# Feed-forward of a graph network layer: five blocks over single tiles become one block over groups of four

## The chip, the cores and the metric

The kernel runs on one core of one Trainium2 chip. The metric is the time of one execution on the device in microseconds (us); lower is better.

## The reference

3125 nodes with 128 features pass through four graph layers. The change touches only the end of the last one and the norm that closes the whole:

```python
rst = ft2.reshape(feat.shape) + feat          # attention's result: `mixed` in the kernel
rst = layer_norm(rst, ln1_g, ln1_b)
h = rst @ W1 + b1                             # 128 -> 512
h = jnp.where(h >= 0, h, prelu_a * h)         # one slope for each of the 512 columns
ffn = h @ W2 + b2                             # 512 -> 128
rst = layer_norm(rst + ffn, ln1_g, ln1_b)
...
x = _layernorm(x + rst, axis=-1)              # the output; x is `node` in the kernel
```

All of this is float32.

## The kernel before

The nodes are padded to 25 tiles of 128. `node` and `mixed` are [128, 25*128] in SBUF: a node is a partition, its features are 128 neighbouring columns of its tile. Everything ahead of `feed_forward` (building edge counts, four aggregations, attention) fills the first 3097.5 us and is left as it is. `feed_forward` then runs a row of blocks. The engines meet at the end of each block, SyncE clears the block's semaphores, and only then does the next block begin:

1. SyncE loads gain, shift, `up`, `down`, the biases and the slopes; VectorE takes `bn_stats` of the 25 tiles of `mixed` (L1884).
2. `normalise` "f1" (L700 to L738): VectorE makes mean and variance in seven small instructions, ScalarE takes the root, VectorE the reciprocal; then VectorE subtracts and multiplies over tiles 0 to 13 in two large instructions, and ScalarE does tiles 14 to 24 one by one (L738).
3. The main block (L1900 to L2003): VectorE multiplies all tiles by the gain and adds the shift (L1909, L1913). Then, tile by tile: ScalarE copies the tile to `staged` (L1987), TensorE transposes it (L1950), ScalarE copies the transposition out of PSUM (L1991), TensorE multiplies by the four chunks of `up` (L696 is the helper `matmul`), ScalarE adds the bias (L1994, four), VectorE makes the part below zero times the slope (L1919, four) and joins it to the part above (L1923), TensorE multiplies by `down` and adds its bias as a product with a row of ones (L696 again), VectorE adds the residual (L1933) and takes `bn_stats` (L1935). The order of TensorE's queue is written out: transposition of tile k+1, `up` of tile k+1, `down` of tile k.
4. `normalise` "f2", as "f1".
5. VectorE applies gain and shift, adds to `node` and takes `bn_stats`, five tiles at a time (L2015 to L2019).
6. `normalise` "f3" on `node`.
7. SyncE stores `node` (L2028, L2030) and waits for it.

A float32 product takes two MATMUL and two LDWEIGHTS instructions; a float32 transposition takes one of each. `Steps.done` puts a wait on an instruction of the engine's own.

## Time and profile before

| | |
|---|---|
| three runs, median (lowest to highest) | 3250.16 us (3248.83 to 3252.35) |
| the profiled execution, its time | 3254.94 us |
| span of that execution, first to last instruction | 3253.2 us |
| `feed_forward`, from the end of attention to the end of the span | 3097.5 to 3253.2: 155.7 us |
| busy over the whole span | DVE 2563.2 us (79%), PE 2516.1 us (77%), ACT 1135.5 us (35%) |
| mean granted clock of TensorE | 0.827 of full speed |

The profile is of one execution, taken on the chip. PE is TensorE's products, PEld its weight loads, DVE is VectorE, ACT ScalarE, POOL GpSimd, SP SyncE. A start time counts from the first instruction of the span. Matmuls are pipelined and their ends are modelled, so that spacing from start to start says more of TensorE than durations do.

### The profile page before, as it was taken

What the parts mean: (1) busy time and instruction counts of PE and PEld (TensorE: products, weight loads), DVE (VectorE), ACT (ScalarE), POOL (GpSimd) and SP (SyncE); (2) the same over time, 40 slices, a digit from 0 to 9 for tenths busy, and PEclk for the clock granted to TensorE, in tenths of its full rate; (3) what the DMA queues carried; (4) which work ended last, traced back from release to release, by engine and by line L of the source; (5) the groups of instructions that cost most, each with busy time, mean ns of one, the idle gap of its engine ahead of it and who ended that gap; (6) DMA issues with size and microseconds to landing.
All of it is one profiled execution on the core that took longest, in us unless ns stands there. A gap on an engine that the chain in (4) does not pass through costs nothing. (4 is left out here: it accounts for less than half of the span.)

```text
span 3253.2 us, 48177 instructions
## 1 busy us (share of the span) xinstructions
PE 2516.1 (77%) x16094; PEld 1165.0 (36%) x16094; DVE 2563.2 (79%) x5295; ACT 1135.5 (35%) x1704; POOL 92.0 (3%) x27
## 2 busy tenths in 40 slices
PE   0113777769989799996499999999889899899953
PEld 0111334434434344443122222222144444444542
DVE  8788999993166433326499999999989999999966
ACT  0001555540032100002111111111178888888832
POOL 5002000000000000002000000000000000000000
PEclk9998999999989799997555555555589999999976
DMA  0000000009300100001800000000021111111000
GB/s 21 0 0 0 1 1 1 1 10 228 69 1 1 41 1 1 21 1 37 125 21 29 30 30 20 30 30 20 1 43 32 28 25 32 31 32 24 20 8 20
DMA packets 183061, 86.98 MB, mean 27 GB/s; under 512 B 168090, under 2 KB 177104, under 8 KB 182376
## 3 DMA queue, kind: packets, MB, share of 16 engines
q1 hardware_dynamic: 181976, 81.48, 10.9%
q10 hardware_dynamic: 912, 3.08, 0.5%
q8 instruction: 123, 2.02, 0.3%
q14 instruction: 50, 0.41, 0.0%
HBM read 50.83 MB, written 23.73 MB: 23 GB/s over the span
## 5 line engine op out<-in xcount | busy, mean ns | idle before, releaser
L1548 DVE CUSTOM_DVE_ANT_0 mixed<-sm_psum,barred 128x800 f32<-128x800 f32 x800 | 731.0, 988 | 18.7 <-PE sm_psum L696 14.1
L1777 DVE SCALAR_TENSOR_TENSOR weights<-weights,at_column 128x2048 f32<-128x2048 f32 (+1 forms) x325 | 692.4, 2199 | 23.6 <-DMA at_column<-edge_counts 15.8
L696 PE MATMUL sm_psum<-keys,queries 96*128 96x512 bf16 x1600 | 659.1, 530 | 58.3 <-DVE partial L1548 34.6
L1760 ACT ACTIVATE weights<-at_psum 128x1024 f32<-128x1024 f32 x625 | 607.1, 1022 | 117.7 <-PE at_psum L696 113.3
L696 PE MATMUL at_psum<-weights,values 128*17 128x256 f32 (+1 forms) x5200 | 340.6, 380 | 39.8 <-DVE weights L1777 38.1
L696 PE MATMUL at_psum<-queries,keys 99*128 (+2 forms) x2600 | 342.0, 276 | 22.9 <-issue 11.9
L1525 ACT ACTIVATE barred<-sm_psum,big 128x512 bf16<-128x512 f32 (+1 forms) x175 | 111.8, 641 | 658.3 <-PE sm_psum L696 658.1
L696 PE MATMUL aggregated<-dense,p_parts 128*128 128x512 f16 (+1 forms) x1575 | 325.2, 363 | 9.9 <-DVE p_parts L1189 5.2
L646 DVE TENSOR_SCALAR wide<-across,feat 128x512 f16<-128x512 f16 (+3 forms) x1432 | 323.5, 296 | 0.0
L696 PE MATMUL count_psum<-wide,node 128*128 128x512 f16 (+3 forms) x1432 | 257.5, 300 | 71.3 <-DVE wide L646 67.9
L696 PEld LDWEIGHTS sm_psum<-keys,queries 96*128 (+1 forms) x1600 | 123.8, 116 | 492.8 <-DVE partial L1548 424.1
L696 PEld LDWEIGHTS at_psum<-queries,keys 99*128 99x128 bf16 x2600 | 226.4, 99 | 181.3 <-ACT weights L1760 117.0
L691 ACT ACTIVATE dense<-count_psum 128x512 f32 x358 | 213.9, 597 | 219.5 <-PE count_psum L696 195.1
L696 PE MATMUL aggregated<-dense,l_parts 128*128 128x512 f16 (+1 forms) x1050 | 215.1, 361 | 32.2 <-DVE l_parts L853 30.9
L696 PEld LDWEIGHTS aggregated<-dense,p_parts 128*128 128x128 bf16 x1575 | 149.4, 99 | 170.0 <-issue 8.8
L1178 DVE SCALAR_TENSOR_TENSOR p_full<-b_p,prop_scale,p_rows 128x128 f32<-128x128 f32 x75 | 26.3, 351 | 226.9 <-ACT p_rows L1168 226.9
L348 PE MATMUL sort_psum<-shape_consts,node 128*128 128x128 f32 x112 | 27.5, 428 | 211.7 <-DVE node L269 211.7
L696 PEld LDWEIGHTS count_psum<-wide,node 128*128 128x128 f16 x1432 | 129.5, 96 | 166.3 <-issue 72.0
L696 PEld LDWEIGHTS at_psum<-weights,values 128*17 128x17 f32 x5200 | 120.1, 98 | 184.3 <-DVE weights L1777 101.7
L1168 ACT ACTIVATE p_rows<-aggregated,prop_scale 128x128 f32<-128x128 f32 x75 | 27.6, 368 | 350.7 <-PE aggregated L696 350.7
L696 PEld LDWEIGHTS aggregated<-dense,l_parts 128*128 128x128 bf16 x1050 | 95.4, 99 | 144.3 <-DVE l_parts L853 31.3
L696 PE MATMUL sm_psum<-sm_eye,sm_column 128*128 128x128 f16 x625 | 102.5, 314 | 44.1 <-DVE big L1536 43.3
(282 smaller groups left out, 1960.4 us busy)
## 6 DMA issues: line engine op xcount, KB each, us to landing
edge_counts<-dense SPq DMA_DIRECT2D x25, 800.0 KB, 9.4
sm_column<-edge_counts SPq DMA_DIRECT2D x25, 800.0 KB, 4.4
at_column<-edge_counts SPq DMA_DIRECT2D x25, 416.0 KB, 4.2
at_column<-edge_counts SPq DMA_DIRECT2D x25, 384.0 KB, 4.7
keys<-parts SPq DMA_DIRECT2D x48, 100.0 KB, 5.9
queries<-parts ACTq DMA_DIRECT2D x24, 100.0 KB, 6.6
queries<-parts SPq DMA_DIRECT2D x24, 100.0 KB, 4.0
node<-in_x SPq DMA_DIRECT2D x5, 320.0 KB, 4.9
```

Of the source, the lines that this page charges most:

```text
L348: ins = pe.transpose(psum[:, first + g, b * 128:(b + 1) * 128], halves[:, now, at:at + 128], eye)
L646: dve.tensor_scalar(wide[w % WIDE][j][:, :], across[:, 0:(W - j) * 128], stream[:, k:k + 1], None, ALU.is_equal).then_inc(wide_set, 1)
L691: act.activation(dense[:, bass.ds(starting[w % AT_ONCE], W * 128)], psum[:, w % BANKS, :], ACT.Copy).then_inc(moved, 1)
L696: return pe.matmul(out, lhs_t, rhs, start=start, stop=stop, skip_group_check=True)
L1168: act.activation(rows[:, t % ROWS, :], projection, ACT.Copy, scale=prop_scale[:, t % TILES:t % TILES + 1]).then_inc(rows_set, 1)
L1178: dve.scalar_tensor_tensor(out=whole, in0=b_p[:, layer, :], scalar=prop_scale[:, j:j + 1], in1=rows[:, t % ROWS, :], op0=ALU.mult, op1=ALU ...
L1525: act.activation(barred[:, s, 4 * g * TP:4 * g * TP + w], turn_place(g)[:, 0:w], ACT.Relu, bias=big[:, 0:1], scale=-BIG).then_inc(mask_set, 1)
L1548: dve.tensor_tensor_reduce(lowered[:, n % 2, 0:w], buffer(n)[:, 0:w], barred[:, s, c * W:c * W + w], 1.0, -FMAX, ALU.subtract, ALU.max, pa ...
L1760: act.activation(to, scores_at(u, units, wide), ACT.Exp, scale=SCORE_SCALE).then_inc(exp_set, 1)
L1777: dve.scalar_tensor_tensor(out=of, in0=of, scalar=FMAX, in1=edges, op0=ALU.min, op1=ALU.mult).then_inc(weighted, 1)
```

## The change

`feed_forward` alone is rewritten; the blocks become one, with no meeting of the engines inside it.

- Tiles go in groups of four (six groups and one of a single tile). `up` is applied with 512 columns at a time, a PSUM bank for each of its four chunks.
- ScalarE no longer adds the bias alone: from each bank it writes `above` = relu(h + b) and `below` = relu(-h - b), two instructions of 512 columns. VectorE joins them: hidden = below * (-slope) + above, one instruction for each chunk.
- The norms with gain and shift are two `scalar_tensor_tensor` instructions for each tile, on VectorE (`normal`), into a `staged` that holds all tiles; the copy to `staged` on ScalarE is gone.
- The first and the last norm are made in two halves, tiles 0 to 15 and 16 to 24.
- GpSimd adds the shift to all of `node` in one instruction (128 partitions, 3200 float32) once the loads have landed; VectorE waits for it before the norm that is added to `node`.
- In the last norm ScalarE does tiles 0 to 15, VectorE 16 to 24; the store goes out in three transfers, the first after tiles 0 to 15.
- All 18 semaphores of the function are cleared once, at its end. Loops are written out.

The lines added, cut:

```diff
@@ feed_forward @@
+    GROUPS = [(g, min(4, TILES - g)) for g in range(0, TILES, 4)]
+    LAST = len(GROUPS) - 1
+    SPLIT = 16
+    EARLY = SPLIT // 4
...
+        NORMS = [(0, 0, SPLIT), (0, SPLIT, TILES), (1, 0, TILES), (2, 0, SPLIT), (2, SPLIT, TILES)]
+        block = ctx.enter_context(nc.Block())
...
+            whole = (TILES - 1) * TP
+            sp.wait_ge(front_set, SPLIT)
+            sp.dma_start(out[0:SPLIT * TP, :].rearrange("(t p) d -> p t d", p=TP),
+                         node[:, 0:SPLIT * D].rearrange("p (t d) -> p t d", d=D)).then_inc(stored, 16)
+            sp.wait_ge(rest_set, TILES - SPLIT)
+            sp.dma_start(out[SPLIT * TP:whole, :].rearrange("(t p) d -> p t d", p=TP),
+                         node[:, SPLIT * D:(TILES - 1) * D].rearrange("p (t d) -> p t d", d=D)).then_inc(stored, 16)
+            sp.dma_start(out[whole:REAL_N, :], node[0:REAL_N - whole, (TILES - 1) * D:TILES * D]
+                         ).then_inc(stored, 16)
+            sp.wait_ge(stored, 48)
...
+            pool.wait_ge(loaded, LOADED)
+            every = node[:, :].rearrange("p (t d) -> p t d", d=D)
+            pool.tensor_tensor(every, every, shift[:, :].unsqueeze(1).broadcast_to([TP, TILES, D]),
+                               ALU.add).then_inc(shifted, 1)
...
+            def spread_of(k, lo, hi):
+                mean, inverse, squared, variance, minus = moments(k, lo, hi)
+                of = stats[:, k, lo:hi, :]
+                step.done(dve.tensor_tensor(inverse, of[:, :, 1], of[:, :, 4], ALU.subtract))
+                dve.tensor_tensor(mean, of[:, :, 1], of[:, :, 4], ALU.add)
+                dve.tensor_tensor(variance, of[:, :, 2], of[:, :, 5], ALU.add)
+                step.done(dve.scalar_tensor_tensor(out=squared, in0=inverse, scalar=0.25, in1=inverse,
+                                                   op0=ALU.mult, op1=ALU.mult))
+                step.done(dve.scalar_tensor_tensor(out=inverse, in0=variance, scalar=1.0 / D, in1=squared,
+                                                   op0=ALU.mult, op1=ALU.add))
+                dve.tensor_scalar(variance, inverse, EPS, None, ALU.add).then_inc(variance_set, 1)
+                step.done(dve.tensor_scalar(mean, mean, 0.5, None, ALU.mult))
+            def root_of(k, lo, hi):
+                mean, inverse, squared, variance, minus = moments(k, lo, hi)
+                dve.wait_ge(root_set, NORMS.index((k, lo, hi)) + 1)
+                step.done(dve.reciprocal(inverse, squared))
+            def normal(k, of, to, more, g):
+                first, n = GROUPS[g]
+                for u in range(n):
+                    i = first + u
+                    ins = dve.scalar_tensor_tensor(out=centred[:, g % 2, u, :], in0=tile(of, i, D), scalar=rstd[:, k, 0, i:i + 1],
+                                                   in1=gain[:, :], op0=ALU.subtract, op1=ALU.mult)
+                step.done(ins)
+                for u in range(n):
+                    i = first + u
+                    ins = dve.scalar_tensor_tensor(out=tile(to, i, D), in0=centred[:, g % 2, u, :], scalar=rstd[:, k, 1, i:i + 1],
+                                                   in1=shift[:, :] if more is None else tile(more, i, D),
+                                                   op0=ALU.mult, op1=ALU.add)
+                return ins
+            def enter(g):
+                if g >= 2:
+                    dve.wait_ge(staged_set, g - 1)
+                normal(0, mixed, staged, None, g).then_inc(staged_set, 1)
+            def prelu(g):
+                n = GROUPS[g][1] * TP
+                if g >= 2:
+                    dve.wait_ge(down_done, g - 1)
+                for c in range(CH):
+                    dve.wait_ge(halves_set, CH * g + c + 1)
+                    dve.scalar_tensor_tensor(out=hidden[:, g % 2, c, 0:n], in0=below[:, g % 2, c, 0:n],
+                                             scalar=less_slope[:, c:c + 1], in1=above[:, g % 2, c, 0:n],
+                                             op0=ALU.mult, op1=ALU.add).then_inc(hidden_set, 1)
+            def leave(g):
+                first, n = GROUPS[g]
+                dve.wait_ge(down_done, g + 1)
+                dve.tensor_tensor(tiles_of(mixed, g), tiles_of(staged, g), down_at(g, n), ALU.add).then_inc(added, 1)
+            def weigh_up(g):
+                first, n = GROUPS[g]
+                dve.wait_ge(added, g + 1)
+                for u in range(n):
+                    ins = measure(1, mixed, first + u)
+                return ins
+            for i in range(SPLIT):
+                ins = measure(0, mixed, i)
+            step.done(ins)
+            spread_of(0, 0, SPLIT)
+            dve.wait_ge(loaded, LOADED)
+            dve.tensor_scalar(less_bias[:, :], up_bias[:, :], -1.0, None, ALU.mult).then_inc(biases_set, 1)
+            dve.tensor_scalar(less_slope[:, :], slope[:, :], -1.0, None, ALU.mult)
+            root_of(0, 0, SPLIT)
+            enter(0)
+            enter(1)
+            for i in range(SPLIT, TILES):
+                ins = measure(0, mixed, i)
+            step.done(ins)
+            spread_of(0, SPLIT, TILES)
+            root_of(0, SPLIT, TILES)
+            for g in range(LAST + 1):
+                prelu(g)
+                if g + 2 <= LAST:
+                    enter(g + 2)
+                if g:
+                    leave(g - 1)
+                    if g >= 2:
+                        weigh_up(g - 2)
+            weigh_up(LAST - 1)
+            leave(LAST)
+            step.done(weigh_up(LAST))
+            spread_of(1, 0, TILES)
+            root_of(1, 0, TILES)
+            dve.wait_ge(shifted, 1)
+            def third(lo, hi):
+                for g in range(lo // 4, -(-hi // 4)):
+                    first, n = GROUPS[g]
+                    step.done(normal(1, mixed, node, node, g))
+                    for u in range(n):
+                        ins = measure(2, node, first + u)
+                step.done(ins)
+                spread_of(2, lo, hi)
+                root_of(2, lo, hi)
+            third(0, SPLIT)
+            mean, inverse, squared, variance, minus = moments(2, 0, SPLIT)
+            dve.scalar_tensor_tensor(out=minus, in0=mean, scalar=-1.0, in1=inverse, op0=ALU.mult,
+                                     op1=ALU.mult).then_inc(shift_set, 1)
+            third(SPLIT, TILES)
+            for i in range(SPLIT, TILES):
+                dve.tensor_scalar(tile(node, i, D), tile(node, i, D), rstd[:, 2, 0, i:i + 1], rstd[:, 2, 1, i:i + 1],
+                                  ALU.subtract, ALU.mult).then_inc(rest_set, 1)
...
+        def _(pe):
+            def turn(g):
+                first, n = GROUPS[g]
+                pe.wait_ge(staged_set, g + 1)
+                if g >= 2:
+                    pe.wait_ge(column_set, g - 1)
+                for u in range(n):
+                    ins = pe.transpose(turn_at(g, n)[:, u * TP:(u + 1) * TP], tile(staged, first + u, D), eye[:, :])
+                ins.then_inc(turned, 1)
+            def rise(g):
+                first, n = GROUPS[g]
+                pe.wait_ge(column_set, g + 1)
+                for c in range(CH):
+                    if g:
+                        pe.wait_ge(halves_set, CH * (g - 1) + c + 1)
+                    matmul(pe, up_at(c, n), up[:, c * 128:(c + 1) * 128], column[:, g % 2, 0:n * TP], True,
+                           True).then_inc(up_done, 1)
+            def fall(g):
+                first, n = GROUPS[g]
+                if g >= 2:
+                    pe.wait_ge(added, g - 1)
+                matmul(pe, down_at(g, n), ones[0:1, 0:TP], down_bias[:, 0:n, :].rearrange("p t d -> p (t d)"), True, False)
+                pe.wait_ge(hidden_set, CH * (g + 1))
+                for u in range(n):
                     for c in range(CH):
+                        ins = matmul(pe, down_at(g, n)[:, u * D:(u + 1) * D], hidden[:, g % 2, c, u * TP:(u + 1) * TP],
+                                     down[:, c, :], False, True)
+                ins.then_inc(down_done, 1)
+            pe.wait_ge(loaded, LOADED)
+            turn(0)
+            rise(0)
+            for g in range(LAST + 1):
+                if g < LAST:
+                    turn(g + 1)
+                    rise(g + 1)
+                fall(g)
...
+            def both(g):
+                first, n = GROUPS[g]
+                act.wait_ge(turned, g + 1)
+                if g >= 2:
+                    act.wait_ge(up_done, CH * (g - 1))
+                act.activation(column[:, g % 2, 0:n * TP], turn_at(g, n), ACT.Copy).then_inc(column_set, 1)
+                for c in range(CH):
+                    act.wait_ge(up_done, CH * g + c + 1)
+                    if g >= 2:
+                        act.wait_ge(hidden_set, CH * (g - 2) + c + 1)
+                    act.activation(above[:, g % 2, c, 0:n * TP], up_at(c, n), ACT.Relu, bias=up_bias[:, c:c + 1])
+                    act.activation(below[:, g % 2, c, 0:n * TP], up_at(c, n), ACT.Relu, bias=less_bias[:, c:c + 1],
+                                   scale=-1.0).then_inc(halves_set, 1)
+            root(0)
+            root(1)
+            act.wait_ge(biases_set, 1)
+            for g in range(LAST + 1):
+                both(g)
+            root(2)
+            root(3)
+            act.wait_ge(shift_set, 1)
+            for i in range(SPLIT):
+                if i == SPLIT // 2:
+                    root(4)
+                act.activation(tile(node, i, D), tile(node, i, D), ACT.Identity, bias=rstd[:, 2, 4, i:i + 1],
+                               scale=rstd[:, 2, 1, i:i + 1]).then_inc(front_set, 1)
...
```

## Rows read from the trace of the kernel before

**Rows 1.** Windows, stages of feed_forward: length, then busy us of each engine
```profile
3106.50:3115.30 8.80, 0.00 (x0) 0.00 (x0) 5.43 (x12) 5.81 (x13) 0.00 (x0) 0.50 0.00 0
...
3122.80:3202.80 80.00, 71.36 (x475) 61.14 (x475) 51.50 (x175) 37.90 (x150) 0.00 (x0) 0.95 0.00 1
...
3212.90:3234.00 21.10, 0.00 (x0) 0.00 (x0) 18.46 (x40) 0.00 (x0) 0.00 (x0) 0.50 0.00 0
...
3243.30:3253.20 9.90, 0.00 (x0) 0.00 (x0) 0.00 (x0) 0.00 (x0) 0.00 (x0) 0.50 0.57 162
```

**Rows 2.** Timeline, first block and first norm: start, us, instruction
```profile
3099.16 1.26 DVE L1884 BATCH_NORM_STATS2 ff_stats<-mixed  x5 [1.64 <-PEq L214]
3101.47 0.50 SPq L1877 DMA_DIRECT2D slope<-in_prelu_a  x1
...
3107.62 0.18 DVE L719 TENSOR_SCALAR ff_rstd<-ff_rstd 128x25 f32<-128x25 f32 x1
...
3109.65 0.31 DVE L727 RECIPROCAL ff_rstd<-ff_rstd 128x25 f32<-128x25 f32 x1
```

**Rows 3.** Waits of SyncE, 3098 to 3108 us
```profile
SPq L1866 <- DMA slope<-in_prelu_a: 3.8, 1, 3.8
```

**Rows 4.** Timeline, TensorE: the first transposition and `up`, at the low clock
```profile
3123.13 0.47 PE L1950 MATMUL ff_psum<-eye,ff_staged 128*128 128x128 f32 x1 [26.71 <-ACT ff_staged L1987]
...
3124.16 1.78 PEld L696 LDWEIGHTS ff_psum<-ff_column,up 128*128 128x128 f32 x8
```

**Rows 5.** Timeline, TensorE's weight loads over one tile, steady state
```profile
3187.94 0.14 PEld L1950 LDWEIGHTS ff_psum<-eye,ff_staged 128*128 128x128 f32 x1 [0.35 <-ACT ff_staged L1987]
...
3188.07 0.97 PEld L696 LDWEIGHTS ff_psum<-ff_column,up 128*128 128x128 f32 x8
...
3189.15 0.97 PEld L696 LDWEIGHTS ff_psum<-down,hidden 128*128 128x128 f32 x8
...
3190.24 0.29 PEld L696 LDWEIGHTS ff_psum<-down_bias,ones 1*128 1x128 f32 x2
...
3190.88 0.14 PEld L1950 LDWEIGHTS ff_psum<-eye,ff_staged 128*128 128x128 f32 x1 [0.36 <-ACT ff_staged L1987]
```

**Rows 6.** Windows, projections of attention: float32 products of 512 columns from idle
```profile
1519.30:1524.00 4.70, 4.67 (x9) 2.54 (x10) 0.82 (x1) 0.79 (x2) 4.64 (x2) 0.53 0.76 273
1524.00:1532.00 8.00, 7.71 (x28) 4.08 (x26) 6.93 (x9) 7.04 (x11) 8.00 (x1) 1.00 0.11 46
```

**Rows 7.** Timeline there, weight loads: a 512-column product, then 512, 128, 128
```profile
1525.22 0.19 PEld L696 LDWEIGHTS ph_psum<-mixed,w_heads 128*128 128x128 f32 x1 [0.24 <-issue]
...
1525.65 0.41 PEld L696 LDWEIGHTS ph_psum<-mixed,w_heads 128*128 128x128 f32 x3 [0.24 <-issue]
```

**Rows 8.** Groups by shape: busy us, mean ns of one, idle before
```profile
L1525 ACT ACTIVATE barred<-sm_psum,big 128x512 bf16<-128x512 f32 x150 | 102.7, 687 | 595.0 <-PE sm_psum L696 594.7
L1923 DVE SCALAR_TENSOR_TENSOR hidden<-ff_biased,below 128x512 f32<-128x512 f32 x25 | 17.3, 693 | 0.9
```

**Rows 9.** Timeline, VectorE: an instruction with a scalar for each partition, and the next
```profile
1049.65 0.34 DVE L1070 SCALAR_TENSOR_TENSOR c_biased<-aggregated,gcn_scale,b_c 128x128 f32<-128x128 f32 x1
1049.90 0.28 DVE L1059 SCALAR_TENSOR_TENSOR node<-c_biased,node 128x128 f32<-128x128 f32 x1
```

**Rows 10.** Timeline, last norm: ScalarE's eleven tiles
```profile
3238.26 4.34 ACT L738 ACTIVATE node<-node,ff_rstd 128x128 f32<-128x128 f32 x11 [2.15 <-DVE ff_rstd L728]
```

**Rows 11.** Timeline, attention's projections: a GpSimd instruction and VectorE under it
```profile
1519.80 21.43 POOL L1425 MEMSET keys<- 3x25600 bf16 x1
...
1525.39 0.81 DVE L1403 TENSOR_TENSOR parts<-rest,parts 128x640 bf16<-128x640 f32 x1
```

**Rows 12.** Timeline, last `bn_stats` of the tiles and what follows it
```profile
3202.50 0.29 DVE L1935 BATCH_NORM_STATS2 ff_stats<-mixed 128x6 f32<-128x128 f32 x1
3203.96 0.20 DVE L711 TENSOR_TENSOR ff_rstd<-ff_stats 128x25 f32<-128x25 f32 x1 [1.16 <-PEq L214]
...
3234.57 0.20 DVE L711 TENSOR_TENSOR ff_rstd<-ff_stats 128x25 f32<-128x25 f32 x1 [0.63 <-PEq L214]
```

More of the change, by code:

```diff
@@ L2004, in feed_forward @@
-        normalise(nc, "f2", mixed, stats, rstd)
-        with ExitStack() as inner:
-            step_sem, = sems(inner, nc, "last_step")
-            block = inner.enter_context(nc.Block())
-            @block.vector
-            def _(dve):
-                step = Steps(dve, step_sem)
-                with dve.Fori(0, TURNS) as t:
-                    step.loop(t, 3)
-                    step.done(dve.tensor_tensor(gained[:, :, :], tiles_of(mixed, t), each_tile(gain), ALU.mult))
-                    step.done(dve.tensor_tensor(staged[:, :, :], gained[:, :, :], each_tile(shift), ALU.add))
-                    step.done(dve.tensor_tensor(tiles_of(node, t), tiles_of(node, t), staged[:, :, :], ALU.add))
-                    for u in range(UN):
-                        dve.bn_stats(stats[:, bass.ds(t * UN + u, 1), :], tile(node, t * UN + u, D))
-                    step.end(TURNS)
@@ new lines, in feed_forward @@
+        down_bias = sb("down_bias", [1, 4, D], F32)
+        centred = sb("centred", [TP, 2, 4, D], F32)
+        staged = sb("ff_staged", [TP, N], F32)
+        column = sb("ff_column", [D, 2, MMW], F32)
+        above = sb("above_zero", [128, 2, CH, MMW], F32)
+        below = sb("below_zero", [128, 2, CH, MMW], F32)
+        hidden = sb("hidden", [128, 2, CH, MMW], F32)
+        psum = ctx.enter_context(nc.psum_tensor("ff_psum", [128, 4096], F32))
+        (loaded, biases_set, step_sem, variance_set, root_set, shift_set, shifted, staged_set, turned, column_set, up_done,
+         halves_set, hidden_set, down_done, added, front_set, rest_set, stored) = sems(
+            ctx, nc, *[f"ff_{n}" for n in (
+                "loaded", "biases_set", "step", "variance_set", "root_set", "shift_set", "shifted", "staged_set", "turned",
+                "column_set", "up_done", "halves_set", "hidden_set", "down_done", "added", "front_set", "rest_set", "stored")])
@@ new lines, in feed_forward, with turn_at, up_at @@
+        loads = [(gain[:, :], ln_g.unsqueeze(0).broadcast_to([TP, D])),
+                 (shift[:, :], ln_b.unsqueeze(0).broadcast_to([TP, D])), (up[:, :], w1),
+                 (down[:, :, :], w2.rearrange("(c p) n -> p c n", p=128)),
+                 (down_bias[:, :, :], b2.unsqueeze(0).unsqueeze(0).broadcast_to([1, 4, D]))]
+        LOADED = 16 * (len(loads) + 2)
+        def turn_at(g, n):
+            return psum[:, g % 2 * MMW:g % 2 * MMW + n * TP]
+        def up_at(c, n):
+            return psum[:, (2 + c) * MMW:(2 + c) * MMW + n * TP]
@@ new lines, in _, with root @@
+        @block.scalar
+        def _(act):
+            def root(norm):
+                k, lo, hi = NORMS[norm]
+                mean, inverse, squared, variance, minus = moments(k, lo, hi)
+                act.wait_ge(variance_set, norm + 1)
+                act.activation(squared, variance, ACT.Sqrt).then_inc(root_set, 1)
+            def both(g):
+                first, n = GROUPS[g]
+                act.wait_ge(turned, g + 1)
[22 more added lines that the diff above has]
+                               scale=rstd[:, 2, 1, i:i + 1]).then_inc(front_set, 1)
```

177 lines of the change are left out of this document (26 added, 151 removed).

## The prediction

> **What bounds the kernel now.** I read the page first (VectorE busy 79% of the span, TensorE 77%), and then dropped these shares, because they are those of the 3097.5 us ahead of `feed_forward`, which stay. The stretch that changes is 155.7 us. The windows by stage [rows 1] show that it is a chain, with a different bound in each link. In the first norm VectorE and ScalarE share the work and TensorE has none. In the 80 us of tiles TensorE is busy for 71.4 and VectorE for 51.5. In the 21.1 us before the last norm VectorE is alone, and in the last 9.9 us nobody computes: the store runs.
>
> The timeline of one tile [rows 5] shows what the 80 us are. A tile takes 3190.88 - 3187.94 = 2.94 us. TensorE's sequence in it is: transposition 0.13, `up` 1.08 (eight instructions in 0.97, 0.121 each), `down` 1.09, bias 0.29, and 0.35 idle for `staged` from ScalarE. So TensorE's queue sets the pace, and a shorter tile needs less TensorE work or less idle time, not less work on VectorE. Ahead of the tiles TensorE waits 26.7 us for its first operand [rows 4].
>
> **The change part by part.** I follow the new program on the clock of the old trace, from 3099.16, where `bn_stats` begins [rows 2]; the same attention block ends ahead of it.
>
> *Start.* The loads land at 3101.47 + 0.50 + 3.8 = 3105.8 [rows 2, 3]; the same seven transfers go out (the down bias four times as wide, 2 KB). Sixteen `bn_stats` at 1.26/5 = 0.25 each, the small instructions of the norm and the root (3106.5 to 3107.8, and 0.25 for ScalarE) end at 3104.7, so this is hidden behind the loads. After them: two tiny `tensor_scalar` and the reciprocal (0.31 [rows 2]), 0.6 in all, 3106.4. Then `enter(0)`: eight `scalar_tensor_tensor` with a scalar for each partition. One lasts 0.34 and the next starts 0.25 after it [rows 9]; with one wait in the middle that is 1.1 + 1.0 = 2.1. TensorE starts its first transposition at 3108.6 instead of 3123.13: **-14.5 us**. What went is the gain and shift pass over all tiles (7.5 us), the two large passes, and three meetings of the engines.
>
> *First rise.* Four transpositions at the low clock take some 1.1 (the first 0.47 [rows 4]). Then comes a wait that is easy to miss. ScalarE's queue has root(1) in front of its first copy, and root(1) needs the variance of tiles 16 to 24, which VectorE makes after `enter(1)` (2.1), nine `bn_stats` (2.2) and the small instructions (1.1): 3108.5 + 5.4 = 3113.9, root 0.25, copy 0.6. Behind root(1) on ScalarE stand the copy and both halves of group 0, and for the copy waits TensorE: its `up` begins at 3114.85. A product instruction of 512 columns takes 0.43 at full clock (1525.22 to 1525.65, a load each [rows 7]) and 0.85 at half. The nearest row is the same form of product after idle: 4.7 us at 0.53 of the clock (the lower level, 1.2 GHz), then 1.00 (2.4 GHz) [rows 6]. So 5.5 of the eight instructions at 0.85 and 2.5 at 0.43: 5.8 us, to 3120.7. The bound above is all eight slow, 6.8.
>
> *One group.* Transpositions 4 x 0.13 = 0.5; then an idle wait, as `rise` needs the copy: the last transposition's tail 0.2, ScalarE's copy of 512 columns 0.6, semaphores 0.1. `rise` is 8 x 0.43 = 3.44, where 4 tiles took 4.3. `fall` is a bias product of 512 columns 0.86 and 32 instructions at 0.121, 3.88: 4.74. Sum 9.6 us for four tiles, against 4 x 2.94 = 11.8. ScalarE in a group: the copy and eight halves at 0.6 (0.687 alone, less the overlap of neighbours [rows 8]), 5.4. VectorE: four joins at 0.65, `enter` 2.1, the residual 0.7, `bn_stats` 0.95: 6.4 [rows 8, 9]. Both lie under TensorE's 9.6; if that cover were gone, 6.4 would be the floor. `fall(g)` needs `hidden` of its own group, which is ready before the previous `fall` ends, so no wait there.
>
> *The loop.* From 3120.7 ScalarE ends the halves of group 0 at 3122.25 and copies `column(1)` behind them: `rise(1)` starts at 3122.95, `fall(0)` ends at 3131.1. Four periods give 3169.5. The last group is one tile: turn and copy 0.8, rise 0.97, `fall(5)` 4.74, `fall(6)` 1.25: 3177.3. VectorE has `leave(5)` 0.7, eight `bn_stats` 1.9, the last tile 0.6 from 3176.1 on: 3179.3. From the first transposition to here 70.7 us; before 3202.79 - 3123.13 = 79.7 [rows 4, 12]: **-9.0 us**.
>
> *To the last variance.* The norm's small part 1.7 (1.1 + root 0.25 + reciprocal 0.34). A group of the second norm with the addition to `node`: 1.1 + 1.1 + four `bn_stats` 0.95 = 3.16. Four groups 12.65, small part 1.7 and 0.2 for `minus`, groups 4 to 6 7.3, wait and small part 1.2: last variance at 3204.05. That is 24.75 us. Before, from 3202.79 to the last variance (3234.57 + 1.3 = 3235.86 [rows 12]) it was 33.1: **-8.3 us**.
>
> *Last norm and store.* Root(4) 0.25 stands in ScalarE's queue ahead of tiles 8 to 15, though these don't need it: eight tiles at 4.34/11 = 0.39 [rows 10] from 3204.3 end at 3207.5, and SyncE's queue has the first transfer ahead of the two others, so VectorE's nine tiles (done at 3206.8) cost nothing. The store begins at 3207.6. From the last variance 3.55 us, before 3243.31 - 3235.86 = 7.45: **-3.9 us**. The store moves the same bytes, 9.9 us [rows 1], in three transfers. Eighteen semaphores are cleared at the end: blocks that ended with eleven and with one left VectorE idle for 1.16 and 0.63 [rows 12], 0.05 for each, so **+0.9 us**.
>
> Sum: -14.5 - 9.0 - 8.3 - 3.9 + 0.9 = -34.8 us; span 3253.2 to 3218.4. The profiled execution took 3254.94, 4.8 above the median, so the sum is laid on the median: 3250.16 - 34.8 = 3215.4. I say 3216.
>
> *GpSimd's addition* is costed at nothing here: VectorE needs it 75 us after it starts. No row shows GpSimd reading SBUF. The nearest is its memset [rows 11]: under it VectorE's `tensor_tensor` of 640 float32 took 0.81 us, no more than elsewhere, which speaks for no cost. That memset only writes, so the other end stays open; it is the first rival.
>
> **The rivals.**
>
> *GpSimd's one instruction holds VectorE up.* It and VectorE wake from the same semaphore at 3105.8; VectorE's first instruction with two SBUF tensors comes 0.6 later. If the two engines share a way into SBUF for the length of an instruction, `enter(0)` waits for all of the addition. Its length by the row: the memset took 21.43/25600 = 0.84 ns for an element [rows 11]; 3200 elements once through is 2.7 us, with two reads and a write taken one after the other 8.0; I take twice through, 5.4. Everything to TensorE's first product hangs on `enter(0)`, and nothing later catches up as TensorE paces the loop: +2.1 to +7.4, as taken +4.8, thus 3220. It decides as soon as GpSimd gets to SBUF within 0.6 us; later, in the loop, VectorE's slack of 3.2 us in each period would swallow most. For it: the two start together. Against: the memset's row.
> The Trainium skill ("SBUF — State Buffer", section "SBUF: two separate sides") says that VectorE with two SBUF inputs and GpSimd reading SBUF take turns, with whole instructions. The page "GPSIMD Engine Reference", section 3.1, has 4497 ns for an addition of 2048 float32, an estimate of 7.0 us for 3200; by it the time would be 3222. No row here shows it.
>
> *TensorE's clock stays at the lower level* (the other side: slower). `rise` would be 6.8 in place of 3.44, `fall` 1.7 + 32 x 0.22 (1.78/8 [rows 4]) = 8.8 instead of 4.74, a period 17.7 in place of 9.6. Over four periods +32, over the rest +15: 3216 + 47 = 3263, slower than before. It decides if the clock is low in more than four of the periods (34.8/8.1). Against it: in the old loop the clock was 0.95 in the mean with TensorE idle for 0.35 in 2.94, and products of 512 columns ran at 1.00 [rows 1, 6]. The new idle stretch is 0.9 in 9.6. Hardly likely.
>
> *VectorE or ScalarE paces the loop.* If waits between the queues made a period of 11 in place of 9.6, +1.4 x 5.5 = +8: 3224. For it: VectorE does `prelu`, `enter`, `leave` in a fixed order, and `leave` waits for `fall`. Against: 3 us of slack.
>
> *The start is shorter.* If the clock rises while ScalarE is waiting for root(1), or neighbours overlap more: -6, 3210.
>
> **How the numbers follow.** Forecast (3211 to 3219, from the clock's bounds, 1.0, and 0.1 us either way at some 30 hand-overs) 0.46; GpSimd's hold 0.37; pacing 0.08; shorter start 0.06; low clock 0.03. The range reaches from the shorter start to both prices of the hold, 3209 to 3224. A measurement of this kernel tells 0.2% (6.5 us) from no change. All cases but the low clock are faster by more than that: faster 0.96, same 0.01, slower 0.03.
>
> **What would show it.** In the new profile: first transposition about 9.4 us after the first `bn_stats`; TensorE idle for 5 us behind it with ScalarE at root(1); a period of 9.6 us from transposition to transposition at clock 1.00; no gap before `fall`; ScalarE idle before tile 8 of the last norm until the last variance; the store 108.4 us after the first `bn_stats`. A gap on VectorE of 2 to 7 us between the reciprocal and the first `centred`, ending with GpSimd's instruction, would prove the first rival. A period over 10.5, or a clock under 0.9, would prove me wrong in the loop.

## The result, and the profile after

| | before | after |
|---|---|---|
| median (lowest to highest) | 3249.49 us (3246.69 to 3252.35), 4 runs | 3220.89 us (3215.87 to 3224.55), 4 runs |
| after over before | | 0.9906, 95% interval 0.9894 to 0.9918 |
| profiled execution, its span | 3254.94, 3253.2 us | 3217.77, 3216.0 us |
| from the first `bn_stats` of `feed_forward` to the span's end | 154.0 us | 124.2 us |

The change makes the kernel faster by 0.94% by the ratio, which is 30.5 us; the two medians differ by 28.6. Forecast were 34.8 us (1.07%). The median is 4.9 above the 3216 predicted.

Executions of one kernel differ by several us in the stages ahead of `feed_forward`, which no version changes: the first `bn_stats` starts anywhere from 3090.4 to 3100.0. So profiles are compared below by the last row of the table, called the stretch: 154.0 to 124.2, -29.8, against -34.8 forecast. Each stretch is read from one profiled execution.

The shares of the page's first line say as little as before, as they are those of the whole span:

```profile
PE 2500.3 (78%) x15914; PEld 1141.7 (35%) x15914; DVE 2545.9 (79%) x5274; ACT 1125.3 (35%) x1602; POOL 98.9 (3%) x28
```

The windows by stage of the changed kernel (columns as in [rows 1]: length, then busy us of PE, PEld, DVE, ACT, POOL, the granted clock, the DMA share, GB/s):

```profile
3098.50:3105.50 7.00, 0.00 (x0) 0.00 (x0) 6.87 (x2) 0.00 (x0) 6.91 (x1) 0.50 0.00 0
3108.20:3178.10 69.90, 58.92 (x295) 37.99 (x295) 42.82 (x119) 34.53 (x64) 0.00 (x0) 0.93 0.00 1
3178.10:3202.60 24.50, 0.00 (x0) 0.00 (x0) 22.98 (x100) 3.63 (x10) 0.00 (x0) 0.52 0.00 0
```

The tile loop is 69.9 us long where it was 80, and TensorE is busy for 58.9 in place of 71.4. The first row is the surprise: in 7.0 us VectorE is "busy" for 6.87 with two instructions, and GpSimd for 6.91 with one. The timeline of the start says which:

```profile
3091.78 3.19 DVE L1910 BATCH_NORM_STATS2 ff_stats<-mixed 128x6 f32<-128x128 f32 x16 [1.34 <-PEq L214]
...
3098.59 6.92 POOL L1902 TENSOR_TENSOR node<-node,shift 128x3200 f32<-128x3200 f32 x1 [1561.18 <-DMA slope<-in_prelu_a]
3098.63 6.91 DVE L1976 TENSOR_SCALAR less_bias<-up_bias 128x4 f32<-128x4 f32 x1 [2.54 <-DMA slope<-in_prelu_a]
...
3105.52 0.24 DVE L1928 RECIPROCAL ff_rstd<-ff_rstd 128x16 f32<-128x16 f32 x1
...
3108.23 0.71 PEld L2028 LDWEIGHTS ff_psum<-eye,ff_staged 128*128 128x128 f32 x4 [19.12 <-issue]
3108.26 1.08 PE L2028 MATMUL ff_psum<-eye,ff_staged 128*128 128x128 f32 x4 [18.91 <-DVE ff_staged L1939]
...
3113.11 0.21 ACT L2067 ACTIVATE ff_rstd<-ff_rstd 128x9 f32<-128x9 f32 x1 [16.84 <-DVE ff_rstd L1922]
3113.23 0.58 ACT L2074 ACTIVATE ff_column<-ff_psum 128x512 f32<-128x512 f32 x1
...
3113.86 5.47 PE L696 MATMUL ff_psum<-ff_column,up 128*128 128x512 f32 x8 [4.51 <-ACT ff_column L2074]
```

The loads land, GpSimd and VectorE wake together, and VectorE's instruction on four numbers in each partition lasts 6.91 us, until GpSimd's ends. The first transposition (its weight load, 3108.23) comes 16.45 us after the first `bn_stats` (3091.78). Behind it stands the second wait, the forecast one: root(1), the copy queued behind it, and TensorE idle for 4.5 us.

TensorE in the loop (timeline: the transpositions of two groups, and `up` between them):

```profile
3130.01 0.47 PEld L2028 LDWEIGHTS ff_psum<-eye,ff_staged 128*128 128x128 f32 x4
3131.41 3.70 PE L696 MATMUL ff_psum<-ff_column,up 128*128 128x512 f32 x8 [0.69 <-ACT ff_column L2074]
...
3139.65 0.47 PEld L2028 LDWEIGHTS ff_psum<-eye,ff_staged 128*128 128x128 f32 x4
```

The period, from transposition to transposition, is 9.64 us for four tiles (2.41 a tile; 2.94 before [rows 5]). `up` waits 0.69 us for ScalarE's copy, and the granted clock from 3119 to 3178 is 1.00. The last norm and the store:

```profile
3202.40 0.17 DVE L1922 TENSOR_SCALAR ff_rstd<-ff_rstd 128x9 f32<-128x9 f32 x1
3202.60 0.21 ACT L2067 ACTIVATE ff_rstd<-ff_rstd 128x9 f32<-128x9 f32 x1 [5.02 <-DVE ff_rstd L1922]
3202.72 3.17 ACT L2094 ACTIVATE node<-node,ff_rstd 128x128 f32<-128x128 f32 x8
...
3205.91 0.39 SPq L1889 DMA_DIRECT2D out_nodes<-node  x1
```

ScalarE idles for 5.02 us with eight tiles ready to be normalised, as root(4) stands ahead of them. By step, from the rows above, the `bn_stats` of the last tile (3177.81 and 0.29 long) and the end of the last variance (3202.40 + 0.17):

| step | forecast | measured |
|---|---|---|
| first `bn_stats` to first transposition (24.0 before) | 9.4 (-14.5) | 16.45 (-7.5) |
| to the end of the loop's last `bn_stats` (79.7 before) | 70.7 (-9.0) | 69.9 (-9.8) |
| to the last variance (33.1 before) | 24.75 (-8.3) | 24.5 (-8.6) |
| to the store (7.45 before) | 3.55 (-3.9) | 3.3 (-4.1) |
| store and end (9.9 before) | 10.8 (+0.9) | 10.1 (+0.2) |
| sum | 119.2 (-34.8) | 124.2 (-29.8) |

One step misses by 7.0 us; the four others together give 2.0 of it back.

### The profile page after: what moved, and what is told of

It is laid out like the page before. It is cut to its first block and busy times, and to the rows that moved or that the text cites. A ratio compares the mean times of both kernels' runs of the same rounds, so it can differ in the third digit from the quotient of the medians.

```text
span 3216.0 us, 47231 instructions
## 1 busy us (share of the span) xinstructions
PE 2500.3 (78%) x15914; PEld 1141.7 (35%) x15914; DVE 2545.9 (79%) x5274; ACT 1125.3 (35%) x1602; POOL 98.9 (3%) x28
## 5 line engine op out<-in xcount | busy, mean ns | idle before, releaser
L696 PE MATMUL sm_psum<-keys,queries 96*128 96x512 bf16 x1600 | 658.8, 530 | 58.4 <-DVE partial L1548 34.8
L646 DVE TENSOR_SCALAR wide<-across,feat 128x512 f16<-128x512 f16 (+3 forms) x1432 | 333.7, 411 | 0.0
L696 PE MATMUL count_psum<-wide,node 128*128 128x512 f16 (+3 forms) x1432 | 257.8, 300 | 71.4 <-DVE wide L646 68.1
```

Source lines behind the costliest of these rows:

```text
L646: dve.tensor_scalar(wide[w % WIDE][j][:, :], across[:, 0:(W - j) * 128], stream[:, k:k + 1], None, ALU.is_equal).then_inc(wide_set, 1)
L696: return pe.matmul(out, lhs_t, rhs, start=start, stop=stop, skip_group_check=True)
```

## The experiments

Each edit is made to the changed kernel alone, save where one is said to combine several. "Stretch" is as above, 124.2 us for the changed kernel. A median is of four runs, with the ratio to the kernel before; where one run was made, its time is given.

| version | stretch us | time us | ratio (interval) |
|---|---|---|---|
| changed kernel | 124.2 | 3220.89 | 0.9906 (0.9894 to 0.9918) |
| GpSimd late | 117.5 | 3215.56 | 0.9893 (0.9876 to 0.9909) |
| no addition | 117.5 | 3212.3, one run | |
| addition in 25 pieces | 121.3 | 3216.3, one run | |
| GpSimd after two `leave` | 117.4 | 3217.87, one run | |
| addition on VectorE | 118.0 | 3216.25 | 0.9888 (0.9872 to 0.9905) |
| root(1) late | 120.7 | 3215.81 | 0.9891 (0.9875 to 0.9908) |
| root(4) last | 120.3 | 3217.58 | 0.9895 (0.9879 to 0.9912) |
| turn ahead | 120.1 | 3214.84 | 0.9890 (0.9873 to 0.9906) |
| join twice | 124.5 | 3218.23, one run | |
| groups of two | 128.1 | 3220.42, one run | |
| four edits, GpSimd late | 109.9 | 3209.16, six runs | 0.9891 (0.9851 to 0.9931) |
| four edits, VectorE adds | 108.4 | 3205.41 | 0.9862 (0.9845 to 0.9878) |

The intervals of the single edits overlap that of the changed kernel, so the medians alone do not rank them; the stretches have to. How far a stretch can be trusted shows in two ways. `less_bias`, VectorE's first instruction behind the loads, starts between 6.74 and 7.14 us after the first `bn_stats`, depending on when the loads land (6.85 in the changed kernel), so differences of up to 0.4 us say nothing. And the three versions in which neither GpSimd works at the start nor VectorE does more (GpSimd late, no addition, after two `leave`) lie within 0.1 us of each other.

### Is it GpSimd's instruction that holds VectorE?

```diff
-            pool.wait_ge(loaded, LOADED)
+            pool.wait_ge(turned, 3)
```

> One edit: GpSimd waits for the third transposition group instead of the loads, so its addition falls into the loop. Theory (GpSimd's instruction holds VectorE up as long as it runs, and only its place made it dear): VectorE goes on at once after the loads, the first transposition comes some 9.5 us after the first bn_stats instead of 16.5, the hold of about 6.9 us reappears inside the loop and TensorE's period of 9.64 us does not move, since hidden and staged are ready some 7 us ahead there. The stretch from the first bn_stats to the end of the span goes from 124.2 to about 117.4, the time about 6.9 us down. Rival 1 (VectorE's first instruction after a DMA wait is slow by itself, GpSimd has nothing to do with it): the 6.9 us stay at less_bias, nothing gained. Rival 2 (the hold in the loop stalls TensorE): gain less than 3 us and a gap on TensorE in one period.

Measured (timeline of this version):

```profile
3097.17 0.17 DVE L1976 TENSOR_SCALAR less_bias<-up_bias 128x4 f32<-128x4 f32 x1 [2.43 <-DMA slope<-in_prelu_a]
...
3121.86 0.47 PEld L2028 LDWEIGHTS ff_psum<-eye,ff_staged 128*128 128x128 f32 x4
...
3122.44 0.68 DVE L1962 TENSOR_TENSOR mixed<-ff_staged,ff_psum 128x512 f32<-128x512 f32 x1
...
3122.65 6.96 POOL L1902 TENSOR_TENSOR node<-node,shift 128x3200 f32<-128x3200 f32 x1 [1586.11 <-PE ff_psum L2028]
3125.78 6.36 DVE L1955 SCALAR_TENSOR_TENSOR hidden<-below_zero,less_slope,above_zero 128x512 f32<-128x512 f32 x4 [2.67 <-ACT below_zero L2080]
...
3131.50 0.47 PEld L2028 LDWEIGHTS ff_psum<-eye,ff_staged 128*128 128x128 f32 x4
```

`less_bias` now takes 0.17 us, and the first transposition comes 9.6 us after the first `bn_stats` (9.4 forecast). GpSimd's instruction is as long as before and VectorE is held again, this time in a join: four joins last 6.36 us, where four in a row with nothing beside them last 2.74. But the period is 9.64 still (3121.86 to 3131.50), as VectorE has slack there. The stretch falls by 6.7.

With the addition left out altogether (the output lacks the shift in the term added to `node`):

```diff
-            pool.tensor_tensor(every, every, shift[:, :].unsqueeze(1).broadcast_to([TP, TILES, D]),
-                               ALU.add).then_inc(shifted, 1)
+            pool.sem_inc(shifted, 1)
```

> GpSimd's addition of the shift to node is left out altogether (so the output lacks the shift in the second norm). Theory: the most that can come back from GpSimd, 6.9 us, stretch of 117.3. If pool_late gives the same, the place is the whole cost. Rival (VectorE is held for another reason): less_bias still lasts 6.9 us and the stretch stays 124.2.

```profile
3099.97 0.17 DVE L1974 TENSOR_SCALAR less_bias<-up_bias 128x4 f32<-128x4 f32 x1 [2.67 <-DMA slope<-in_prelu_a]
```

The stretch is 117.5 us as well. So no cost of GpSimd is left once its instruction runs in the loop: the loop hides it in full.

### Do they share, or take turns?

```diff
-            pool.tensor_tensor(every, every, shift[:, :].unsqueeze(1).broadcast_to([TP, TILES, D]),
-                               ALU.add).then_inc(shifted, 1)
+            for t in range(TILES):
+                pool.tensor_tensor(tile(node, t, D), tile(node, t, D), shift[:, :], ALU.add).then_inc(shifted, 1)
```

> GpSimd adds the shift tile by tile, 25 instructions of 128 float32, still from the loads on. If the hold is by instruction, VectorE waits at most for one piece of some 0.3 to 0.4 us at each of its instructions that clash, 17 of them up to the first transposition: 2 to 6 us late against 9.5, and a stretch between 119 and 123. If GpSimd keeps the way to SBUF until its queue is empty, VectorE is held for at least 6.9 us as in one instruction, stretch 124 or more. If the two share by element, VectorE's instructions become longer (0.34 to 0.6 or so) with no gap.

```profile
3100.16 9.97 POOL L1902 TENSOR_TENSOR node<-node,shift 128x128 f32<-128x128 f32 x22 [1561.09 <-DMA slope<-in_prelu_a]
3100.19 0.45 DVE L1975 TENSOR_SCALAR less_bias<-up_bias 128x4 f32<-128x4 f32 x1 [2.74 <-DMA slope<-in_prelu_a]
...
3102.67 1.81 DVE L1938 SCALAR_TENSOR_TENSOR ff_staged<-centred,ff_rstd,shift 128x128 f32<-128x128 f32 x4
```

The instruction that was held for 6.91 us is held for 0.45, the length of one piece (9.97/22 = 0.45). After that each group of four 128x128 instructions of the norm takes some 1.8 us in place of 1.14, 0.45 each: the two engines alternate. Three instructions of only 128x9 that meet the last pieces last 0.38 to 0.49 in place of 0.17. The first transposition comes 11.5 us after the first `bn_stats`, 1.9 later than with GpSimd late, and the stretch is 3.8 longer than with no addition at all. They take turns by whole instructions; the length of GpSimd's instruction sets the longest wait.

Which instructions of VectorE are held shows when GpSimd runs in the middle of the loop, once two groups have left it:

```diff
-            pool.wait_ge(loaded, LOADED)
+            pool.wait_ge(added, 2)
```

> GpSimd's addition waits for the residual of group 1, so that VectorE's next work under it is four bn_stats (one SBUF tensor each), then joins and norms (two). If only instructions that need VectorE's second way into SBUF are held, the four bn_stats run at once at 0.29 us each under GpSimd and the next join is the one held; the period stays 9.64. If every VectorE instruction is held, the bn_stats wait for 6.9 us too. Stretch about 117.5 in both, as hidden is some 7 us ahead.

```profile
3140.95 0.87 DVE L1910 BATCH_NORM_STATS2 ff_stats<-mixed 128x6 f32<-128x128 f32 x4
3141.11 6.97 POOL L1902 TENSOR_TENSOR node<-node,shift 128x3200 f32<-128x3200 f32 x1 [1598.33 <-DVE mixed L1962]
...
3143.70 6.92 DVE L1955 SCALAR_TENSOR_TENSOR hidden<-below_zero,less_slope,above_zero 128x512 f32<-128x512 f32 x4 [1.88 <-ACT below_zero L2080]
```

`bn_stats`, with one operand, runs under GpSimd's instruction in its usual 0.87. The joins, with two operands from SBUF, do not: four take 6.92. The residual `mixed` in the version with GpSimd late (one operand from SBUF, one from PSUM) took 0.68, as without GpSimd, whose instruction covers its last 0.47. `less_bias`, with one small operand, is held. So it is the kind of the instruction that decides, and not its size.

The shift can also be added by VectorE, a group at a time, inside the loop. GpSimd's addition is gone and VectorE's wait counts the seven groups; only the added work is shown:

```diff
+                some = tiles_of(node, g).rearrange("p (t d) -> p t d", d=D)
+                dve.tensor_tensor(some, some, shift[:, :].unsqueeze(1).broadcast_to([TP, n, D]),
+                                  ALU.add).then_inc(shifted, 1)
```

> VectorE adds the shift itself, a group of tiles of node at the end of each turn of the loop (seven instructions, 0.6 us for 512 columns), GpSimd does nothing. Theory: VectorE has some 3 us of slack in each period of 9.64, so 3.7 us of work more cost at most the last one, 0.2; the start loses its 6.9 us: stretch 117.5, like pool_late. Rival (VectorE has no slack left in its order): period over 10 us, stretch over 120.

Stretch 118.0, period 9.64. Six instructions of 0.68 us and one of 0.27 take less of VectorE's time than the hold did, and they cost the kernel at most the 0.5 us by which the stretch is above the version without any addition; 0.15 of that is loads that landed later.

### The three waits that were forecast

Root(1), placed behind the work of group 0 on ScalarE:

```diff
             root(0)
-            root(1)
             act.wait_ge(biases_set, 1)
             for g in range(LAST + 1):
                 both(g)
+                if g == 0:
+                    root(1)
```

> One edit: in ScalarE's queue the second root (tiles 16 to 24) moves behind the copy and the halves of group 0. Theory (TensorE's idle 4.5 us between its first transpositions and its first up product is ScalarE standing at root(1)): the idle falls to about 0.7 us, the first up product starts 3.8 us sooner. VectorE's reciprocal and its joins of group 0 wait longer instead, some 3 us, but fall(0) needs them only 3.5 us after the halves. Stretch from 124.2 to about 120.6, time 3.6 us down. Rival (VectorE's later joins stall fall(0), or the low clock lasts longer in time because the engine began sooner): gain under 1.5 us, with a gap on TensorE ahead of fall(0).

```profile
3113.29 5.33 PE L696 MATMUL ff_psum<-ff_column,up 128*128 128x512 f32 x8 [0.75 <-ACT ff_column L2074]
```

Stretch 120.7: 3.5 us come back. TensorE waits 0.75 for the copy in place of 4.51. VectorE now waits 4.38 for root(1), and the joins of group 0 behind it start only at 3120.97.

Root(4), placed behind all sixteen tiles:

```diff
-                if i == SPLIT // 2:
-                    root(4)
                 act.activation(tile(node, i, D), tile(node, i, D), ACT.Identity, bias=rstd[:, 2, 4, i:i + 1],
                                scale=rstd[:, 2, 1, i:i + 1]).then_inc(front_set, 1)
+            root(4)
```

> One edit: the last root stands behind ScalarE's sixteen tiles of the last norm, not in front of the ninth. ScalarE ends its tiles at about 3200.8 on the clock of the changed kernel's profile (3194.4 + 6.3) instead of 3205.9, and the first transfer of 1 MB goes out then; VectorE's nine tiles still end at 3205.6. Theory A (the tail of 10.1 us is the transfer of 1.5 MB, 2/3 of it can go first): the tail behind the last tile falls by 3 to 5 us, stretch 120 to 121. Theory B (the tail is mostly a fixed latency of a transfer and its end): only the 0.3 us between VectorE's and ScalarE's end and some 2 us are gained, stretch 122 to 124.

```profile
3202.82 6.26 ACT L2092 ACTIVATE node<-node,ff_rstd 128x128 f32<-128x128 f32 x16 [0.60 <-DVE ff_rstd L2013]
...
3209.11 0.39 SPq L1889 DMA_DIRECT2D out_nodes<-node  x1
...
3214.01 0.38 SPq L1892 DMA_DIRECT2D out_nodes<-node  x1
3214.43 0.44 SPq L1894 DMA_DIRECT2D out_nodes<-node  x1
```

ScalarE's sixteen tiles run without a hole, and two thirds of the store (16 of 25 tiles) leave 4.9 us ahead of the rest. From the start of the last issue to the end of the span it is now 5.9 us (3220.3 - 3214.43) in place of 7.8 (3216.0 - 3208.22); the last issue itself comes 2.0 us sooner after the first `bn_stats` (114.4 in place of 116.4). Stretch 120.3, -3.9.

The transposition of group g+2, placed ahead of `down` of group g, so that the copy runs under `down`:

```diff
+            turn(1)
             for g in range(LAST + 1):
                 if g < LAST:
-                    turn(g + 1)
                     rise(g + 1)
+                    if g + 2 <= LAST:
+                        turn(g + 2)
                 fall(g)
```

> TensorE's queue has the transpositions of group g+2 ahead of fall(g) instead of those of g+1 behind it, so ScalarE's copy out of PSUM runs under fall. Theory (the period is TensorE's queue with a hole of 0.7 to 0.9 us in which it waits for that copy): period from 9.64 to about 8.8 us, six holes: 4 to 5 us, stretch 119.5. Rival (ScalarE's copy then stands behind eight halves and comes late, or a group's staged is not there yet): the hole moves ahead of rise and stays as long, gain under 1 us.

```profile
3131.60 3.60 PE L696 MATMUL ff_psum<-ff_column,up 128*128 128x512 f32 x8
...
3135.04 0.60 PE L2028 MATMUL ff_psum<-eye,ff_staged 128*128 128x128 f32 x4
...
3143.73 0.60 PE L2028 MATMUL ff_psum<-eye,ff_staged 128*128 128x128 f32 x4
```

The period is 8.69 and `up` waits for nothing. Stretch 120.1, -4.1.

### Is TensorE the bound of the loop, and was the group's size right?

Each join is made twice, the first time into a spare tile, at 0.75 us more each; nothing else of the computation changes:

```diff
+                    step.done(dve.scalar_tensor_tensor(out=spare[:, 0:n], in0=below[:, g % 2, c, 0:n],
+                                                       scalar=less_slope[:, c:c + 1], in1=above[:, g % 2, c, 0:n],
+                                                       op0=ALU.mult, op1=ALU.add))
```

> VectorE makes each join of the two halves twice, the first time into a spare buffer: about 3 us of VectorE work more in each period. Theory (TensorE's queue alone sets the period, VectorE lies under it with 3.2 us to spare): the period stays 9.64 us to within 0.1 and the stretch grows by under 1 us (the last group). Rival (VectorE or the hand-overs pace the loop): period over 11 us, stretch up by more than 8.

```profile
3130.45 0.47 PEld L2032 LDWEIGHTS ff_psum<-eye,ff_staged 128*128 128x128 f32 x4
...
3140.09 0.47 PEld L2032 LDWEIGHTS ff_psum<-eye,ff_staged 128*128 128x128 f32 x4
```

The period stays 9.64 with 3 us more work on VectorE in each, and the stretch is 0.3 longer, which is what the loads landed later (7.14 after the first `bn_stats` in place of 6.85).

Groups of two tiles:

```diff
-    GROUPS = [(g, min(4, TILES - g)) for g in range(0, TILES, 4)]
+    GROUPS = [(g, min(2, TILES - g)) for g in range(0, TILES, 2)]
...
-                for g in range(lo // 4, -(-hi // 4)):
+                for g in range(lo // 2, -(-hi // 2)):
```

> The changed kernel with groups of two tiles (256 columns) instead of four; nothing else. Theory (the period is TensorE's queue: transpositions 0.14 each, a hole of about 0.7 for the copy, up 8 x 0.22, bias 2 x 0.22, down 16 x 0.115): two tiles take 0.25 + 0.75 + 1.8 + 0.45 + 1.85 = 5.1 us, four 10.2 against 9.64: stretch up by 3 to 4 us, to about 128. Rival (the number of semaphores and small instructions matters more, ScalarE at nine of 0.37 to 0.38 us for a group): period over 5.6 for two, stretch over 131.

```profile
3130.20 0.25 PEld L2028 LDWEIGHTS ff_psum<-eye,ff_staged 128*128 128x128 f32 x2
3131.17 1.99 PE L696 MATMUL ff_psum<-ff_column,up 128*128 128x256 f32 x8 [0.47 <-ACT ff_column L2074]
...
3135.49 0.25 PEld L2028 LDWEIGHTS ff_psum<-eye,ff_staged 128*128 128x128 f32 x2
```

Two tiles take 5.29 us, so four take 10.58 in place of 9.64. Of the 0.94 the hole for the copy explains 0.25: it is 0.47 on PE in each period of 5.29 (0.94 for four tiles), where it was 0.69 in 9.64. Most of the rest is in products that take more than half of the time with half of the columns: the eight of `up` 1.92 in place of 3.63, the two of the bias 0.62 in place of 1.05. Stretch 128.1.

### All together

First GpSimd late, root(1) late, root(4) last and turn ahead:

> The four edits together: GpSimd's addition after the third transposition group, second root behind group 0, last root behind ScalarE's sixteen tiles, transpositions a group ahead of fall. If the causes are separate places on one path, their gains add: in the profiled stretches 6.7 + 3.5 + 3.9 + 4.1 = 18.2 us, stretch from 124.2 to 106.0, time some 18 us under the changed kernel and 48 under the kernel before (ratio 0.985). Rival (ScalarE's queue, with copy, eight halves and root, becomes late once TensorE's holes are gone, or the hold of VectorE by GpSimd is no longer covered by a period of 8.7): only 13 to 16 us, and a gap on TensorE in the period in which GpSimd works.

Stretch 109.9 where the sum of the single gains gives 106.0. One of the six executions took 3250.57 us, 39 more than the next. It pulls the ratio up and widens its interval; by the medians alone the ratio is 0.987. GpSimd starts one group earlier on the loop's clock (transpositions run ahead now) and falls on the joins of group 1, which the late root(1) has pushed back:

```profile
3122.28 9.44 DVE L1955 SCALAR_TENSOR_TENSOR hidden<-below_zero,less_slope,above_zero 128x512 f32<-128x512 f32 x4
3122.42 0.66 PE L2028 MATMUL ff_psum<-eye,ff_staged 128*128 128x128 f32 x4 [1.13 <-DVE ff_staged L1939]
3123.16 7.34 POOL L1902 TENSOR_TENSOR node<-node,shift 128x3200 f32<-128x3200 f32 x1 [1582.26 <-PE ff_psum L2028]
3124.06 5.46 PE L696 MATMUL ff_psum<-down,hidden 128*128 128x128 f32 x32
...
3134.00 0.66 PE L2028 MATMUL ff_psum<-eye,ff_staged 128*128 128x128 f32 x4 [1.04 <-DVE ff_staged L1939]
...
3135.64 3.84 PE L696 MATMUL ff_psum<-down,hidden 128*128 128x128 f32 x32
```

GpSimd's instruction lasts 7.34 us here, some 0.4 more than elsewhere. It begins while the second of these joins runs (3122.95 to 3123.70), so it seems to wait for VectorE as VectorE waits for it.

Two causes offered themselves: GpSimd's hold, and the late root(1), by which `staged` of group 2 comes 1.1 us late whatever GpSimd does. The last version takes GpSimd out, with the shift added by VectorE in the loop:

> The four edits together, but with the shift added by VectorE inside the loop (one instruction for each group of four tiles) instead of by GpSimd, so that no instruction of GpSimd runs beside VectorE. From the first bn_stats of the second norm to the span's end: 124.2 us for the changed kernel, less 6.2 (shift moved to VectorE), 3.5 (first root late), 3.9 (last root late) and 4.1 (turn ahead) = 106.5 us, if what the version with GpSimd in the loop lost (109.9 instead of 106.0) was GpSimd's hold. Every instruction of VectorE under 2 us, fall(0)'s 32 products in about 3.8 us instead of 5.46. Rival: the loss came from the late first root, which makes the joins of group 1 and so the second turn late whatever the shift does; then turn(2) and turn(3) still wait about 1 us each and the stretch is 109 us or more.

```profile
3121.70 0.66 PE L2029 MATMUL ff_psum<-eye,ff_staged 128*128 128x128 f32 x4 [1.13 <-DVE ff_staged L1936]
...
3123.41 5.36 PE L696 MATMUL ff_psum<-down,hidden 128*128 128x128 f32 x32
...
3131.61 0.14 PEld L2029 LDWEIGHTS ff_psum<-eye,ff_staged 128*128 128x128 f32 x1 [0.24 <-issue]
...
3133.61 3.65 PEld L696 LDWEIGHTS ff_psum<-down,hidden 128*128 128x128 f32 x32 [0.76 <-DVE hidden L1952]
...
3140.30 0.14 PEld L2029 LDWEIGHTS ff_psum<-eye,ff_staged 128*128 128x128 f32 x1 [0.24 <-issue]
```

Stretch 108.4, between the two expectations: neither is right alone. From `down` to `down` the period with the hold was 11.58 (3124.06 to 3135.64); here it is 10.2 (3123.41 to 3133.61), and the next one, from transposition to transposition, 8.69. So the hold cost 1.4 us there, 1.04 of them in the wait of the transposition at 3134.00, which is gone; the two stretches (109.9 and 108.4) differ by as much. The wait of 1.13 for `staged` is still here, and so is a `down` of 5.36 us in place of 3.84, which I had put down to GpSimd. These two more than cover the 1.9 us that are missing from the expected 106.5. The slow `down` goes with the clock (windows of this version, columns as above):

```profile
3119.00:3121.70 2.70, 1.57 (x5) 0.39 (x3) 2.67 (x10) 2.70 (x6) 0.00 (x0) 1.00 0.00 0
...
3123.40:3125.30 1.90, 1.90 (x10) 1.90 (x10) 1.90 (x5) 0.00 (x0) 0.00 (x0) 0.50 0.00 0
```

The granted clock is at its lower level (1.2 GHz) from 3123.4 to 3125.3 and for a part of the time on either side, after TensorE was busy for only 1.57 in 2.7. With root(1) late alone TensorE was idle for 2.1 us before `up` of group 1 and the clock stayed 1.00. Here it was idle for 1.86 in that place and for 1.13 once more ahead of the transposition at 3121.70. Which of this makes the clock fall was not tried and stays open. This version is the fastest: 3205.41 us, ratio 0.9862 (0.9845 to 0.9878), its median 44.6 us under that of the kernel before, measured beside it.

## Why the prediction was right and where it missed

*Right in mechanism, and near in size.* TensorE paces the loop: period 9.64 against 9.6, clock 1.00, and doubling the joins changed nothing. The wait for root(1) is there (4.5 us on PE, about 5 forecast), and moving root(1) leaves 0.75 of it. The hole for the copy is there (0.69 on PE, 0.92 on its weight loads, 0.9 forecast), and turning ahead closes it. The second norm's 24.75 came as 24.5, and ScalarE's wait at root(4), with the store behind it, as 3.3 for 3.55. The first `up` took 5.47 for 5.8. The end was over-priced: +0.2 in place of +0.9. The 0.9 was taken for the clearing of 18 semaphores, from the idle time after short blocks; what the clearing costs by itself no run shows, as the store was also split in three.

*Missed: "GpSimd's addition is costed at nothing here".* It was the first rival, with a chance of 0.37, and it is what happened: +7.0 us at the first transposition, of +2.1 to +7.4. I leaned on the row of the memset [rows 11], which only writes, as evidence about an instruction that reads two operands, and gave the doubt away to a chance and not to the sum. The price of the middle, 5.4 us by "twice through", was also low: the instruction takes 6.92, or 2.16 ns for an element.
I had it also wrong which instruction would be the first to be held. I looked for VectorE's first one with two SBUF tensors, 0.6 us behind; it was `less_bias`, with one operand of 128x4 and woken by the same semaphore 0.04 us after GpSimd. So the 0.6 us of grace did not exist.
The Trainium skill ("SBUF — State Buffer", section "SBUF: two separate sides") calls the shared port pair an exclusive lock, taken for the whole instruction by whichever engine starts first; here the trace agrees, 6.91 beside 6.92 us, and with pieces of 0.45 the hold is 0.45. By the Trainium skill ("GPSIMD Engine Reference", section 3.1) the estimate was 7.0 us; the trace has 6.92.

*The sum.* 119.2 + 7.0 (hold) - 0.8 (loop) - 0.3 (second norm) - 0.2 (to the store) - 0.7 (end) = 124.2. Without the hold the same kernel is at 117.5, 1.7 under the forecast. The range, 3209 to 3224, held the time because it reached to the rival's prices; the forecast's own bounds, 3211 to 3219, do not hold it. That the other four steps were over-priced by 2.0 us together, and so hid part of the 7.0, is luck.

## What to carry to other kernels

That the result of an instruction is needed late, and that its engine is idle, does not make it free. Ask which instructions of another engine it holds up, how long one instruction of it is, and what that engine has to do in that time. Start it where the other engine has slack (6.7 and 6.8 us of 7 came back here), give the work to the other engine (6.2), or cut it up (2.9). In a queue in order, look at every small instruction that waits for a late value and stands ahead of work that is ready: two roots of 0.2 us cost 3.5 and 3.9 us.

## What of the hardware was not expected

- VectorE is held by GpSimd even in a `tensor_scalar` of 128x4 float32 with one operand in SBUF (6.91 us in place of 0.17), while `bn_stats` of 128x128 runs at full speed under the same instruction.
- The profile shows a held instruction as busy and not as waiting: the row of `less_bias` names 2.54 us of waiting for the load and no wait for GpSimd. Only a duration far from its kin tells of it, and in a group of x4 the mean hides that.
- GpSimd's addition takes 6.92 to 6.97 us for 3200 float32 in each partition in one instruction (7.34 where a join was running when it began), and 25 of 128 take 11.2 us, 0.45 each, with VectorE in between.
- TensorE's clock fell for a few us in the middle of the loop in both versions with all four edits (0.79 in the mean from 3125 to 3131 in the first of them); in the changed kernel and its ten other versions it is 1.00 there. The cause stays open.
